# A graph network on one core: one edge tile in 32 is looked up by TensorE from a table in SBUF instead of gathered

## What was changed

In each edge step, one tile in 32 (the last tile of every fourth round, from the fifth group of four rounds on) is no longer gathered. Its 128 rows are looked up by TensorE from a copy of the whole table in SBUF, held as three bfloat16 parts of each float. A sender is split into 512 low keys and 25 tops: a one-hot of the low key times the table gives the rows of all tops, and VectorE keeps the right top. The 25 tops are spread over four rounds (7, 6, 6 and 6). The table is loaded and cut in the first eight rounds of the step. The second matmul now multiplies all 128 partitions at once (four matmuls of 128 columns in place of eight of 64), with a PSUM bank for each of two rounds. The order of the bodies changes on TensorE, ScalarE and VectorE, and `ohb` and `new` have two buffers in place of four.

```diff
@@ edge_step, GpSimd
-                    for j in range(8):
+                    for j in range(7 if n % QUAD == LOOKED and n >= UNAIDED * QUAD else 8):
@@ edge_step, TensorE
                     wait(pe, h_ok, n)
-                    wait(pe, t_ok, n.back(1))
-                    for c in range(2):
-                        nc.tensor.matmul(y_ps[:, c, 0:TILES * D], one_bf[:, :], b1_parts[:, 0:TILES * D], start=True, stop=False)
+                    wait(pe, t_ok, n.back(2))
+                    y = y_ps[n.half]
+                    nc.tensor.matmul(y[:, :], one_bf[:, :], b1_parts[:, :], start=True, stop=False)
                     for i in range(TILES):
-                        for c in range(2):
-                            q = slice(64 * c, 64 * c + 64)
-                            ins = nc.tensor.matmul(y_ps[:, c, D * i:D * i + D], h[n.half][q, P * i:P * i + P], w_mid[q, q],
-                                                   start=False, stop=i == TILES - 1)
+                        ins = nc.tensor.matmul(y[:, P * i:P * i + P], h[n.half][:, P * i:P * i + P], w_mid[:, :],
+                                               start=False, stop=i == TILES - 1)
                     ins.then_inc(y_ok, 1)
 
                 def body(n, i=None, j=None):
+                    second(n.back(1))
+                    wait(pe, ohb_ok, n.back(2))
                     sums(n.back(3))
                     turn(n.back(3))
-                    second(n.back(1))
                     if i is not None:
                         nodes.pe_late(pe, i, j)
...
-                    landed(pe, g_in, n, 128)
+                    if n.b == LOOKED and not (isinstance(n.m, int) and n.m < UNAIDED):
+                        pe.wait_ge(g_in[n.b], n.m * 112 + (112 + 16 * UNAIDED))
+                        held(pe, passed)
+                        pe.wait_ge(tile_ok, n.m - LAST_LOOK)
+                        held(pe, passed)
+                    else:
+                        landed(pe, g_in, n, 128)
                     for i in range(TILES):
                         ins = nc.tensor.matmul(h_ps[n.half][:, P * i:P * i + P], g[n.b][:, i, :], ident[:, :], start=False,
                                                stop=i == TILES - 1)
                     ins.then_inc(pre, 1)
+                    if looks(n):
+                        look(n)
+
+                def look(n):
+
+                    pe.wait_ge(hot_ok, n.m - (LAST_LOOK - 1))
+                    held(pe, passed)
+                    if n.b or not isinstance(n.m, int):
+                        pe.wait_ge(quarter_ok, order(n))
+                        held(pe, passed)
+                    a, b = D * TOP_CUTS[n.b], D * TOP_CUTS[n.b + 1]
+                    for c in range(KEYS // P):
+                        for k in range(3):
+                            ins = nc.tensor.matmul(x_ps[:, 0:b - a], low_hot[:, P * c:P * c + P], parts[:, k, c, a:b],
+                                                   start=c == 0 and k == 0, stop=c == KEYS // P - 1 and k == 2)
+                    ins.then_inc(looked, 1)
@@ edge_step, ScalarE
                 def body(n, i=None, j=None):
-                    scale(n.back(1))
+                    if isinstance(n.m, int) and n.n < 8:
+                        load_pieces(n.n)
+                    square(n.back(1))
+                    silu(n, i, j)
+                    root(n.back(1))
                     if i is not None:
                         if i == BEHIND:
                             wait(act, added, n.back(BEHIND))
                         nodes.act_late(act, i, j)
-                    silu(n, i, j)
-                    if i is not None:
                         nodes.act_late_dma(act, i, j)
@@ edge_step, VectorE
+                def cut_pieces(r):
+
+                    for k in range(2 * r, 2 * r + 2):
+                        dve.wait_ge(piece_in[k % 4], (k // 4 + 1) * (32 if k % 4 == 3 else 16))
+                        c, (a, b) = k // 4, (D * TOP_CUTS[k % 4], D * TOP_CUTS[k % 4 + 1])
+                        left = staged[k % 4][:, 0:b - a]
+                        for i in range(3):
+                            if i:
+                                v.tensor_tensor(left, left, parts[:, i - 1, c, a:b], ALU.subtract).then_inc(piece_step, 1)
+                                dve.wait_ge(piece_step, 5 * k + 2 * i)
+                            v.tensor_copy(parts[:, i, c, a:b], left).then_inc(piece_step, 1)
+                            dve.wait_ge(piece_step, 5 * k + 2 * i + 1)
+
+                def hot(n):
+
+                    dve.wait_ge(key_in, (n.m - LAST_LOOK) * 16 + 16)
+                    held(dve, passed)
+                    for c in range(KEYS // P):
+                        ins = v.tensor_scalar(low_hot[:, P * c:P * c + P], low_key[:, :], part4[:, c:c + 1], None, ALU.is_equal)
+                    ins.then_inc(hot_ok, 1)
+
+                def select(n):
+
+                    dve.wait_ge(looked, order(n) + 1)
+                    held(dve, passed)
+                    a, b = TOP_CUTS[n.b], TOP_CUTS[n.b + 1]
+                    of = of_top[:, 0:(b - a) * D].rearrange("p (h d) -> p h d", d=D)
+                    v.scalar_tensor_tensor(of, row_f[:, a:b].rearrange("p (h d) -> p h d", d=1).broadcast_to([P, b - a, D]),
+                                           top_f[:, bass.ds(n.m + 1, 1)], x_ps[:, 0:(b - a) * D].rearrange("p (h d) -> p h d", d=D),
+                                           ALU.is_equal, ALU.mult).then_inc(of_top_ok, 1)
+                    dve.wait_ge(of_top_ok, order(n) + 1)
+                    held(dve, passed)
+                    v.tensor_reduce(quarter[n.b], of.rearrange("p h d -> p d h"), AX_X, ALU.add).then_inc(quarter_ok, 1)
+
+                def whole_row(n):
+
+                    dve.wait_ge(quarter_ok, order(n) + 1)
+                    held(dve, passed)
+                    v.tensor_tensor(halves, flat(buf["xin"]), flat(buf["xh"]), ALU.add).then_inc(tops_ok, 1)
+                    dve.wait_ge(tops_ok, n.m - (LAST_LOOK - 3))
+                    held(dve, passed)
+                    v.tensor_tensor(g[LOOKED][:, TILES - 1, D:2 * D], halves[:, 0:D], halves[:, D:2 * D], ALU.add).then_inc(tile_ok, 1)
...
                 def body(n, i=None, j=None):
+                    if looks(n.back(1)):
+                        select(n.back(1))
+                    if n.b == 0 and looks(n.back(1)):
+                        whole_row(n.back(1))
+                    if n.b == 0 and looks(n):
+                        hot(n)
                     one_hots(n)
+                    receivers(n.back(2))
+                    squares(n.back(1))
                     add_sums(n.back(3))
                     finish(n.back(3))
-                    normed(n.back(1))
+                    scaled(n.back(1))
+                    if isinstance(n.m, int) and 0 < n.n <= 8:
+                        cut_pieces(n.n - 1)
                     if i is not None:
                         nodes.dve_late(dve, i, j)
```

More of the change, by code:

```diff
@@ L63 @@
 TOPS = -(-N_TABLE // KEYS)
+TOP_CUTS = [0, 7, 13, 19, 25]
+LOOKED = 2
+UNAIDED = 4
 LO_CUTS = [0, 22, 43, 64, 86, 107, 128]
@@ L496, in gnn_kernel @@
                 work.update(dec=(dec_w0, dec_w1, dec_b1, out), x2_d=x2_d)
-            edge_step(nc, idx_all, loc_all, local_d, edge_d, ps_d[s], pr_d[s], base_sb, agg, ew0[s], w1[f"edge_blk{s}"],
-                      parts_of(f"edge_blk{s}"), one_bf, ident, row_f, part64, vecs, eps_c, f"edge_blk{s}", s < STEPS - 1, count_sb, work)
+            edge_step(nc, idx_all, loc_all, local_d, key_d, buf, enc_w0, edge_d, ps_d[s], pr_d[s], base_sb, agg, ew0[s], w1[f"edge_blk{s}"],
+                      parts_of(f"edge_blk{s}"), one_bf, ident, row_f, part_f, part64, vecs, eps_c, f"edge_blk{s}", s < STEPS - 1, count_sb, work)
 def sort_by_window(nc, src, dst, edge_attr, src_d, dst_d, attr_d, base_d, count_sb, row_f, part_f, ident):
@@ L1993, in edge_step @@
         red, sd, rs = (sb(k, [P, 8]) for k in ("red", "sd", "rs"))
-        idle = sb("idle", [P, 2])
+        idle = sb("idle", [P, 2 * QUAD])
         h_ps = [ps(f"hps{i}") for i in range(2)]
-        y_ps = ctx.enter_context(nc.psum_tensor(tag + "yps", [P, 2, 512], F32))
-        y_all = y_ps[:, :, 0:TILES * D]
-        t_ps, agg_ps, keys, n_ps = ps("tps"), ps("aggps"), ps("keys"), ps("nps")
+        y_ps = [ps(f"yps{i}") for i in range(2)]
+        t_ps, agg_ps, x_ps, n_ps = ps("tps"), ps("aggps"), ps("xps"), ps("nps")
+        keys = agg_ps[:, 2 * WIN:3 * WIN + 1]
+        parts = sb("parts", [P, 3, KEYS // P, TOPS * D], BF16)
+        low_key, low_hot, part4 = sb("low_key", [P, P], F16), sb("low_hot", [P, KEYS], BF16), sb("part4", [P, KEYS // P])
+        flat = lambda a: a[:, :, :, :].rearrange("p a b c -> p (a b c)")
+        staged = [buf["h"][:, :], buf["new"][:, :], flat(buf["t"]), flat(buf["stage"][0])]
+        of_top = spare[:, :, :].rearrange("p t e -> p (t e)")
```

(107 more changed lines are left out.)

29 lines of the change are left out of this document (13 added, 16 removed).

## The computation

```python
def _mlp(x, w0, b0, w1, b1):
    return jax.nn.silu(x @ w0 + b0) @ w1 + b1
...
n = _ln(_mlp(node_feat, ...), node_enc_g, node_enc_beta)
e = _ln(_mlp(edge_feat, ...), edge_enc_g, edge_enc_beta)
for s in range(S):                                   # S = 2
    ce = jnp.concatenate([e, n[senders], n[receivers]], axis=-1)
    e = e + _ln(_mlp(ce, edge_blk_w0[s], ...), edge_blk_g[s], edge_blk_beta[s])
    agg = jax.ops.segment_sum(e, receivers, num_segments=num_nodes)
    cn = jnp.concatenate([n, agg], axis=-1)
    n = n + _ln(_mlp(cn, node_blk_w0[s], ...), node_blk_g[s], node_blk_beta[s])
return _mlp(n, dec_w0, dec_b0, dec_w1, dec_b1)
```

## Where the time went without the edit

| | |
|---|---|
| median of three runs | 11,671.99 us |
| the profiled execution | 11,670.38 us, span 11,668.6 us |
| busy: PE, PEld, DVE, ACT, POOL | 75%, 54%, 53%, 46%, 73% |
| edge step one, 4,700 to 7,500 us | granted clock 0.79, DMA share 0.40 |
| edge step two, 7,900 to 11,000 us | granted clock 0.77, DMA share 0.30 |
| mean of one, 6,000 to 6,500 us | root 300 ns, warm-up 203 ns, SiLU 687 ns, reciprocal 203 ns, scaling 691 ns, `oha` 677 ns, `ohb` 683 ns |
| PE busy there, for 50 rounds | sums 47.5 us, transposes 45.4 us, edge term 60.5 us |

### Profiler output for the unedited kernel

The page is one execution under the profiler, slowest core; times in us unless marked ns, Lnnn a source line. Parts: engine busy times, 40 slices in busy tenths (PEclk is TensorE's granted clock), DMA queues, the critical chain, the costliest instruction groups (busy, mean ns, idle before and its releaser), DMA issues. The chain is left out here.

```text
span 11668.6 us, 213155 instructions
## 1 busy us (share of the span) xinstructions
PE 8757.5 (75%) x62905; PEld 6310.6 (54%) x62905; DVE 6224.8 (53%) x13945; ACT 5406.8 (46%) x8550; POOL 8572.6 (73%) x9018
## 2 busy tenths in 40 slices
PE   5778888888887777777777777766666777777776
PEld 4667777666665555545555555544444444444444
DVE  9988888787786444444444444433333333333333
ACT  0146666555554444444444444434444444444444
POOL 6777777777772777777777777767777777777776
PEclk9789999999998777777777778777777777777777
DMA  2322222222222333333344434432222223333332
GB/s 75 63 43 54 53 53 54 52 54 53 53 53 51 95 95 95 95 95 97 96 103 104 103 100 104 104 78 69 69 69 69 69 69 72 72 72 74 73 72 59
DMA packets 1364068, 869.13 MB, mean 74 GB/s; under 512 B 896223, under 2 KB 1049840, under 8 KB 1362557
## 3 DMA queue, kind: packets, MB, share of 16 engines
q1 hardware_dynamic: 960162, 583.07, 18.2%
q0 software_dynamic: 287776, 227.99, 12.2%
q10 hardware_dynamic: 115376, 49.25, 1.7%
HBM read 627.59 MB, written 247.78 MB: 75 GB/s over the span
## 5 line engine op out<-in xcount | busy, mean ns | idle before, releaser
L2054 POOL DMA_INDIRECT edge_blk_g<-sender_part,idx_all x6256 | 5917.7, 946 | 2140.6 <-issue 1906.7
L157 POOL DMA_INDIRECT gather_ring<-sender_x,idx_all x2422 | 2295.0, 948 | 776.0 <-issue 770.5
L2110 PE MATMUL edge_blk_hps<-ident,edge_blk_g 128*128 128x128 f32 x6256 | 1224.7, 357 | 1992.0 <-DMA edge_blk_g<-sender_part,idx_all 1991.5
L2110 PEld LDWEIGHTS edge_blk_hps<-ident,edge_blk_g 128*128 128x128 f32 x6256 | 1049.8, 252 | 2743.3 <-DMA edge_blk_g<-sender_part,idx_all 2706.6
L2198 DVE SCALAR_TENSOR_TENSOR agg<-edge_blk_aggps,vecs,agg 64x64 f32 x1564 | 442.9, 283 | 3086.0 <-PE edge_blk_aggps L2070 2909.9
L2126 ACT ACT_TABLE_LOAD x1564 | 2006.6, 1283 | 59.7 <-ACTq L1151 31.9
L2140 ACT ACTIVATE edge_blk_h<-edge_blk_hps,vecs 128x512 f32<-128x512 f32 x782 | 537.5, 687 | 2813.8 <-PE edge_blk_hps L2110 2790.7
L2181 DVE TENSOR_REDUCE edge_blk_red<-edge_blk_sq 128x8 f32<-128x512 f32 x782 | 536.3, 686 | 1285.4 <-ACT edge_blk_sq L2132 1272.8
L2105 PE MATMUL edge_blk_hps<-edge_blk_oha,edge_blk_win 128*128 128x512 f32 x1564 | 1151.0, 826 | 27.7 <-DMA edge_blk_win<-receiver_part 27.7
L2093 PEld LDWEIGHTS edge_blk_yps<-w_edge_blk,edge_blk_h 64*128 64x128 f32 x12512 | 1013.5, 241 | 253.2 <-issue 253.2
L2093 PE MATMUL edge_blk_yps<-w_edge_blk,edge_blk_h 64*128 64x64 f32 x12512 | 1136.0, 335 | 10.1 <-issue 10.1
(11 more groups left out here) (284 smaller groups left out, 12469.3 us busy)
## 6 DMA issues: line engine op xcount, KB each, us to landing
edge_blk_e<-edge_state SPq DMA_DIRECT2D x782, 256.0 KB
edge_state<-fl_e SPq DMA_DIRECT2D x391, 256.0 KB
edge_blk_g<-sender_part,idx_all POOLq DMA_INDIRECT x6256
edge_blk_dlb<-local_dst SPq DMA_DIRECT2D x1564, 64.0 KB
edge_state<-edge_blk_new SPq DMA_DIRECT2D x391, 256.0 KB
gather_ring<-sender_x,idx_all POOLq DMA_INDIRECT x2422
edge_blk_win<-receiver_part SPq DMA_DIRECT2D x1564, 16.0 KB
fl_attr<-attr_slots SPq DMA_DIRECT2D x391, 32.0 KB
```

The costliest lines, as they stand in the source:

```text
L157: pool.indirect_dma_start(out=gr[:, n % RING, ring_place(j), :], out_offset=None, in_=table, in_offset=bass.IndirectOffsetOnAxis(ap=idx_al ...
L2054: pool.indirect_dma_start(out=g[n % QUAD][:, i, 64 * c:64 * c + 64], out_offset=None, in_=ps_d, in_offset=bass.IndirectOffsetOnAxis(ap=idx ...
L2110: ins = nc.tensor.matmul(h_ps[n.half][:, P * i:P * i + P], g[n.b][:, i, :], ident[:, :], start=False, stop=i == TILES - 1)
```

## Forecast, written ahead of the run

The prediction took a serial loop through ScalarE, VectorE and TensorE to bound each round: +960 us, plus 130 for node work and 60 for cutting tables, less some overlap, about +1,030, giving 12,700 us, range 12,200 to 13,150.

## Timing with the edit

Slower: a run takes 19.3% more time than it did.

The kernel after the change takes 13,912.38 us (median of 8 runs, 13,907.5 to 13,925.67) against 11,666.44 us before (8 runs): a ratio of 1.1928, 95% interval 1.1915 to 1.1941. That is 2,246 us more, where about 1,030 more was forecast. The direction held; the time lies outside the range that was given.

A forecast was written before the change was run, and what follows sets the result against it.

The forecast's parts named there:

- The direction: Whole kernel: slower, chance 0.88, against faster 0.09 and same 0.03.
- That the gathers would stop setting the pace: Both edge steps: a serial loop once a round replaces GpSimd's gathers as limit, 10.8 to 12.0 us, taken as 11.4.
- The other way that the forecast named: Both edge steps: loop parts overlap more, GpSimd stays the limit, about 11,450 us; no own chance, faster overall 0.09.
- The 6.1 us from the first matmuls to the sums: Each round: SiLU, table load, root, scaling, selection and two one-hots run in series, about 6.1 us.
- Step one's round: Edge step one: four rounds take 46.8 us with hot rows and row assembly, 6.7 more than before.
- step two's: Edge step two: four rounds, without transposes, take 43.6 us, 3.5 more than before.
- TensorE's part behind the wait ahead of the sums: TensorE each round: sums, transposes, receiver and edge terms, gather passes, about 5.9 us, some 4.7 at full clock.
- The node work: Node tiles' work, until now in TensorE's slack: adds some 130 us.
- The loop: Both edge steps: longer rounds add 960 us over 94 groups of four.
- First nine rounds of each step: Start of each edge step: cutting the tables adds 60 us.
- overlap: Whole kernel: some overlap among the added terms is taken off, 120 us by the reflection's count.
- The 235 us of missing gathers: Both edge steps: one gather in 32 removed saves 235 us if GpSimd stayed the limit, four rounds 38.8 us.

## Afterwards

### Why the time rose by twice the forecast

**The main cause, shown.** The new order made one serial loop of each round: first matmuls, SiLU, table load, root of the round before, scaling, selection, two one-hots, sums, window and edge terms, gather passes. With the root put back ahead of the SiLU and the selection moved behind the one-hots, and all the added work kept, the kernel took 11,452.99 us in place of 13,912.38: the loop is worth 2,459 us, and the change without it gains 213 us. The root's place was worth 1,733 us of it (12,179.16 us with that alone put back), the selection's place the other 726. What the slow clock costs is inside this figure: TensorE's part of the loop took from 3.9 to 6.8 us in step one, by the clock that it was granted.

One link of the loop was left untested. Ahead of the sums of round n-3 TensorE waits, by `wait(pe, ohb_ok, n.back(2))`, for the one-hot of round n-2, which these sums do not use; before the change there was no such wait. In one round of step two `oha` is done at 10,008.20 us and the window term, which needs it, starts at 10,009.91, behind `ohb` and the sums. By these rows the wait could be worth up to 1.7 us a round inside the closed loop (an estimate; no run left it out). With the root back in its place and no lookup it cost nothing that shows.

**That the gathers would stop setting the pace: right.** The forecast said that ScalarE's root behind the SiLU closes a loop through all engines but GpSimd. In the trace, 9,100 to 10,900 us, ScalarE, VectorE and TensorE wait for each other once in each of 146 rounds (1,041.6, 922.4 and 508.0 us), and GpSimd idles 433.7 us for TensorE. The other way that the forecast named, gathers as the limit and about 11,450 us, is what the kernel does once the loop is open: 11,452.99 us.

**The 6.1 us from the first matmuls to the sums: right.** Summed from rows of before and of the first layer, it measured 6.1 us in three rounds of four. In the fourth the selection is followed by the row's assembly and the hot rows, and this took 1.8 us, not the 1.2 us of the forecast: mean 6.53. The load of the root's table is 1.28 us of it. The Trainium skill, "ScalarE: Activation LUTs", section "What ACT_TABLE_LOAD costs", gives 1,283 ns for the load, as here, and 1,380 ns of drain on top; no drain shows in this trace, where the root starts 0.13 us after the load's end.

**Step one's round: near; step two's: the step that failed.** The forecast was 11.7 us in step one, measured 11.92. For step two it took the same terms less the transposes, 10.9 us, and measured was 12.32. The term that was mis-sized is TensorE's part behind the wait ahead of the sums. The forecast took it between full clock (4.7 us with transposes) and the mean of step one's rows before (5.9), and so a midpoint. In step two it was, from the start of the sums to the next SiLU, 12.32 - 6.53 = 5.8 us, where the forecast's terms leave 4.5. In step one it was 5.4, where they leave 5.3; but single rounds ran from 3.9 us at full clock to 6.8, so that the midpoint fitted there is in part luck: the granted clock was 0.84 in step one after (4,500 to 5,500 us; before 0.79), and 0.78 in step two (9,500 to 10,500).

In step two the mean granted clock hardly changed, 0.77 before (7,900 to 9,700 us) and 0.78 after, but its slow part moved. Before, the window and edge terms stood ahead of the wait for the gathered rows, 2.9 us a round, and so had slack behind them (step two before, 180 rounds):

```profile
PE edge_blk_hps L2110 <- DMA edge_blk_g<-sender_part,idx_all: 525.4, 180, 5.2
L2105 PE MATMUL edge_blk_hps<-edge_blk_oha,edge_blk_win 128*128 128x512 f32 x360 | 277.5, 862 | 0.0
```

After, the lookup and the second matmul run at full clock, TensorE waits 3.5 us for the one-hots, and the terms behind the wait, all on the loop, run at half in many rounds: the window term took 2.08 us a round on average (1.54 before), the edge term 1.71 (1.30). Why the clock was lower in step two than in step one no run shows; step two has no transposes in the loop, so a round of it has less work behind the same wait. The Trainium skill, "TensorE: Matmul & The Clock Gate", section "What's actually happening", says that the throttled state is the default and activity releases it. By that rule work that fills the wait makes the kernel faster, and the run agrees. With the second matmul done three times over, 2.8 us more work a round, the time fell by 1,190 us to 12,722.64, the granted clock of the stretch rose from 0.78 to 0.96, and a round of step two took 10.48 us. With two thirds of the lookup's matmuls left out the time rose by 229 us to 14,141.68; a round of step two stayed at 12.34 us, and one of step one went from 11.92 to 12.74.

**The node work: wrong by a factor of four.** The forecast gave it 130 us. Rounds with node work took 13.63 and 13.44 us, 1.71 and 1.12 more than the others of their step; over 191 rounds each that is 541 us. Before, they took 10.02 us against 10.00: the pieces fell into waits. In the loop they lengthen both parts, from SiLU to the sums to 7.1 us (6.5 without node work), from the sums to the next SiLU to 6.6 us in step one and 6.3 in step two (5.4 and 5.8). They stand on three engines in turn, between transposes and window term on TensorE, behind the scaling on VectorE, between SiLU and root on ScalarE. When the loop was opened, they were hidden again (9.69 us).

**The sum.** The loop: (1.92 + 2.32) x 381 rounds = 1,615 us (forecast 960). Node work: 541 (130). First nine rounds of each step, in which the table is loaded and cut: 84 (60). Together 2,240 of the 2,246 us measured. The forecast's own terms add up to 1,150, of which it took 120 off for overlap; no such overlap shows. The 235 us of missing gathers are in none of these terms, as the gathers no longer limit; they appear, as 213 us, only in the run with the loop open.

**The lookup's work is not the cause.** Twelve more matmuls a round on an engine busy 73% of the time look like the culprit. But the kernel with all of them and an open loop is the fastest of all that ran, and with no lookup and the root in its new place it still took 12,198.60 us, 534 more than before. With neither, it took 11,669.14 us, the time before. The two edits add up badly: root's place alone 529 us (12,198.60 against 11,669.14), with the lookup 1,733, since the selection makes the same loop longer and past the gathers' pace.

### What to carry to other kernels

When engines run software-pipelined bodies, follow each program's order once round: if an operation of round n-1 stands behind one that needs round n, and something that round n+1 needs stands behind that, a loop of one round is closed, and its length, not the busiest engine, sets the pace. Cost TensorE's part of such a loop at both clock levels (here 3.9 us at full clock, up to 6.8 us where the clock was low) and not at the mean, and count side work that until now fell into slack at its full size. To test for it, add work inside the suspected wait or move one operation across another: if the engine's own work were the limit, the first would cost its full size and the second nothing.

### What the runs showed of the hardware that was not expected

- More TensorE work made the kernel faster, less made it slower: 8 float32 matmuls and two bias matmuls more a round, -1,190 us; 8 bfloat16 matmuls less a round, +229 us.
- Behind a wait of 3.0 us for the one-hots TensorE ran at 2.4 GHz in one round (5,114.86 to 5,118.78 us, granted clock 1.00) and at 1.2 GHz in another (10,010 to 10,012 us, 0.50).
- The granted clock settled into patterns that repeat over several rounds. In step one of the kernel after, rounds came in a cycle of twelve, 10.0 to 14.2 us long, in step two in one of eight, 11.2 to 14.1 us. In step two the spread is the 1.8 us of the fourth round's extra work and TensorE's part behind the wait, whose length goes with the clock. A mean clock of 0.78 says little: what counts is which matmuls had the 0.5.
- In one round of step two, 10,002.78 to 10,015.34 us, the sums at half clock took 1.12 us against 0.69 at full, and the gather passes 1.82 against 1.05; only the window and edge terms, with 512 columns, came near to doubling (2.08 and 1.91 against 1.02).
